# An own tile of VectorE between AND and XOR, and eight tiles made in the prologue

## What was changed

VectorE's own tile of step k + 1 is computed between AND and XOR of step k, and is left out in every fourth step. Two own tiles of each of steps 0 to 3 are made in the prologue, read from the PSUM bank of the rows of head 3. Steps 0 to 3, not 0 to 2, are compared ahead of the loop. ScalarE casts F ahead of G, with compare tiles between. The shares of the engines move: ScalarE from 258 tiles to 267, GpSimd from 228 to 219, VectorE stays at 26. The scaling of s_own reads and writes PSUM first. All sums of group 0 are taken between AND and XOR of step 16.

```diff
@@ -46,7 +46,7 @@
     NEAR = (512 - TJ * HEADS * HC) // (TJ * HEADS)
     NU = 5
     PRE = 3
-    LEAD = 3
+    LEAD = 4
     LAST_WEIGHED = QUADS - 1
     LOAD_AT = {2: 5, 3: 8, 4: 12, 5: 15, 6: 19, 7: 23}
     PITCH = 256
@@ -60,20 +60,24 @@
     MOMENTS = QUADS + 11
     LATE = 16
 
-    FIRST_TILES = (6, 7)
+    FIRST_TILES = (5, 6, 7, 8)
+    FIRST_OWN = (2, 2, 2, 2)
+    OWN_AT = (3, 5, 7, 8, 9, 11, 13, 15)
     EARLY_TILES = 1
     MEANWHILE, MEANWHILE_2 = 1, 2
-    POOL_FIRST, POOL_EARLY = 4, 6
+    POOL_FIRST, POOL_EARLY = 4, 26
 
     def act_tiles(k):
 
         if k < len(FIRST_TILES):
             return FIRST_TILES[k]
-        return 9 - (k % 3 == 0) if k < QUADS else 8 - (k % 4 == 0) if k < STEPS - 3 else 8
+        return 9 if k < QUADS else 8 + (k % 3 == 0)
 
     def dve_tiles(k):
 
-        return 1 if LEAD <= k < STEPS - 3 else 0
+        if k < len(FIRST_OWN):
+            return FIRST_OWN[k]
+        return 1 if k % 4 and k < STEPS - 3 else 0
 
     def units_before(q):
 
@@ -217,6 +221,7 @@
         transposed = sem("transposed")
         act_compared = sem("act_compared")
         pool_compared = sem("pool_compared")
+        own_compared = sem("own_compared")
         step_set = sem("step_set")
         step_done = sem("step_done")
         rest_set = sem("rest_set")
@@ -406,7 +411,17 @@
                 pool.wait_ge(pool_chain, 4)
                 nc.gpsimd.tensor_scalar(shift[:, g], shift[:, g], -1.0, None, ALU.mult).then_inc(shift_set, 1)
 
-            compare(0, tiles(0)[1][:POOL_FIRST])
+            leading = [(k, tile) for k in range(LEAD) for tile in tiles(k)[1]]
+
+            def lead(count):
+
+                for k, tile in leading[:count]:
+                    last = compare(k, [tile])
+                    if tile == tiles(k)[1][-1]:
+                        last.then_inc(pool_compared, 1)
+                del leading[:count]
+
+            lead(POOL_FIRST)
             pool.wait_ge(x_loaded[X_CUTS.index(QUADS // 2)], 16)
 
             half = CHUNK // 2
@@ -414,18 +429,16 @@
             nc.gpsimd.dma_start(edge[:, 0, :, half:], adj[0, :, :, half:]).then_inc(edge_loaded[0], 16)
             for c in range(1, NC):
                 load_edges(c)
-            compare(0, tiles(0)[1][POOL_FIRST:]).then_inc(pool_compared, 1)
-            compare(1, tiles(1)[1]).then_inc(pool_compared, 1)
-            compare(2, tiles(2)[1][:POOL_EARLY])
+            lead(POOL_EARLY - POOL_FIRST)
 
             pool.wait_ge(exps_F_set, 1)
             for m in range(units_before(0)):
                 weigh_F(m)
             for m in units_during(LEAD):
                 weigh_F(m)
-            compare(2, tiles(2)[1][POOL_EARLY:]).then_inc(pool_compared, 1)
             for m in range(units_before(0)):
                 leave_F(m)
+            lead(len(leading))
 
             for k in range(LEAD, STEPS):
                 work = units_during(k)
@@ -545,14 +558,16 @@
                 some = tiles(k)[0]
                 done = 0
                 for n, m in enumerate(work):
+                    first_F(m)
+                    until = (2 * n + 1) * len(some) // (2 * len(work))
+                    compare(k, some[done:until])
                     first_G(m)
-                    first_F(m)
-                    if n + 1 < len(work):
-                        until = (n + 1) * len(some) // len(work)
-                        compare(k, some[done:until])
-                        done = until
-                if k < STEPS - 1:
-                    compare(k, some[done:]).then_inc(act_compared, 1)
+                    done = (n + 1) * len(some) // len(work)
+                    last_compare = compare(k, some[until:done])
+                if work:
+                    last_compare.then_inc(act_compared, 1)
+                elif k < STEPS - 1:
+                    compare(k, some).then_inc(act_compared, 1)
                 else:
                     for blocks in parts(k):
                         compare(k, tiles(k, blocks)[0]).then_inc(act_compared, 1)
@@ -595,16 +610,38 @@
                 dve.wait_ge(rows_psum, n + 1)
                 nc.vector.tensor_copy(s_rows[:, h, g * ROWS:(g + 1) * ROWS], row_bank[n]).then_inc(rows_set[n % 2], 1)
 
+            def tile_steps(k):
+                return sum(dve_tiles(m) > 0 for m in range(k + 1))
+
+            early = [(k, tile) for k in range(len(FIRST_OWN)) for tile in tiles(k)[2]]
+
+            def early_tile():
+
+                k, (h, u, e) = early.pop(0)
+                dve.wait_ge(rows_set[1], HEADS // 2)
+                dve.wait_ge(d_set, k + 1)
+                to, s, dd = compare_operands(k, h, u, e)
+                last = nc.vector.tensor_scalar(to, row_bank[h], dd, 0.0, ALU.add, ALU.max)
+                if not early or early[0][0] > k:
+                    last.then_inc(own_compared, 1)
+
+            def own_tiles(k):
+
+                if k >= STEPS or k < len(FIRST_OWN) or not dve_tiles(k):
+                    return
+                dve.wait_ge(transposed, k + 1)
+                if k >= NS:
+                    dve.wait_ge(step_done, k - NS + 1)
+                for h, u, e in tiles(k)[2]:
+                    to, s, dd = compare_operands(k, h, u, e)
+                    last = nc.vector.scalar_tensor_tensor(to, s, dd, edgeT_u8[k % NT][:, u, :, e], ALU.add, ALU.min)
+                last.then_inc(own_compared, 1)
+
             def take_step(k, n=0):
 
                 dve.wait_ge(transposed, k + 1)
                 if dve_tiles(k):
-                    if k >= NS:
-                        dve.wait_ge(step_done, k - NS + 1)
-                    for h, u, e in tiles(k)[2]:
-                        to, s, dd = compare_operands(k, h, u, e)
-                        last = nc.vector.scalar_tensor_tensor(to, s, dd, edgeT_u8[k % NT][:, u, :, e], ALU.add, ALU.min)
-                    dve.wait_ge(dve_chain, link(last))
+                    dve.wait_ge(own_compared, tile_steps(k))
                 dve.wait_ge(act_compared, k + 1 + n)
                 dve.wait_ge(pool_compared, k + 1 + n)
                 words = words_of(parts(k)[n])
@@ -636,6 +673,8 @@
                     last = nc.vector.tensor_reduce(x_part[:, n:n + 1], xT_sb[:, x_part_cols(n)], AX.X, ALU.max, apply_absolute_value=True)
                 if t == QUADS - 2:
                     parts_taken = link(last)
+                if t in OWN_AT:
+                    early_tile()
                 if t == EARLY:
                     dve.wait_ge(dve_chain, link(nc.vector.tensor_reduce(w_top[:, 0:1], proj[:, 0:D_ALL], AX.X, ALU.max,
                                                                         apply_absolute_value=True)))
@@ -725,10 +764,10 @@
             take_rest(0)
 
             dve.wait_ge(s_own_psum, 1)
+            own_scores = own_bank[:, 0:GROUPS * IB * HEADS].rearrange("p (b h) -> p b h", h=HEADS)
             dve.wait_ge(dve_chain, link(nc.vector.tensor_tensor(
-                s_own[:, :, :], own_bank[:, 0:GROUPS * IB * HEADS].rearrange("p (b h) -> p b h", h=HEADS),
-                top[:, :].unsqueeze(1).to_broadcast([P, GROUPS * IB, HEADS]), ALU.add)))
-            nc.vector.tensor_scalar(s_own[:, :, :], s_own[:, :, :], (SLOPE - 1.0) / STEEP, 0.0, ALU.mult, ALU.min).then_inc(ratio_arg_set, 1)
+                own_scores, own_scores, top[:, :].unsqueeze(1).to_broadcast([P, GROUPS * IB, HEADS]), ALU.add)))
+            nc.vector.tensor_scalar(s_own[:, :, :], own_scores, (SLOPE - 1.0) / STEEP, 0.0, ALU.mult, ALU.min).then_inc(ratio_arg_set, 1)
 
             for k in range(STEPS):
                 work = slot_units(k)
@@ -739,15 +778,13 @@
                 if work:
                     leave_G(work[0])
                 if k == QUADS:
-                    for b in range(SUMS // PER_BANK):
+                    for b in range(BANKS):
                         take_sums(0, b)
                 if len(work) > 1:
                     weigh_G(work[1])
+                own_tiles(k + 1)
                 if k > 0:
                     take_rest(k)
-                if k == QUADS:
-                    for b in range(SUMS // PER_BANK, BANKS):
-                        take_sums(0, b)
                 for n in range(1, len(parts(k))):
                     take_step(k, n)
                     take_rest(k, n)
```

## The program it belongs to

```python
Wh = (h @ W.T).reshape(n, K, OUT_DIM).transpose(1, 0, 2)          # n 8192, K 4, OUT_DIM 32
score_src = jnp.einsum('knd,kd->kn', Wh, a1)[:, :, None]
score_dst = jnp.einsum('knd,kd->kn', Wh, a2)[:, None, :]
e = jax.nn.leaky_relu(score_src + score_dst, NEG_SLOPE)
e = jnp.where((adj == 0)[None, :, :], -jnp.inf, e)
alpha = jax.nn.softmax(e, axis=-1)
h_prime = jnp.einsum('kij,kjd->kid', alpha, Wh)
x = _layernorm(x + h_prime.transpose(1, 0, 2).reshape(n, K * OUT_DIM), axis=-1)
```

## Baseline

| what | value |
|---|---|
| time, median of 3 runs | 246.17 us (246.01 to 246.38) |
| the profiled execution's own time | 247.0 us |
| its span, slowest core | 245.2 us (all cores 241.0 to 245.2 us) |
| VectorE (DVE) busy | 216.6 us, 88% |
| GpSimd (POOL) busy | 203.6 us, 83% |
| ScalarE (ACT) busy | 195.1 us, 80% |
| TensorE (PE) busy, matmuls recorded | 185.0 us, 75% |
| chain that ended last, by engine | DVE 34%, PE 25%, issue 19%, POOL 17% |

### Its profile

The page is one execution under the profiler, slowest core; times in us unless marked ns, Lnnn a source line. Parts: engine busy times, 40 slices in busy tenths (PEclk is TensorE's granted clock), DMA queues, the critical chain, the costliest instruction groups (busy, mean ns, idle before and its releaser), DMA issues.

```text
span 245.2 us, 10385 instructions; the slowest of 8 cores (241.0 to 245.2 us)
## 1 busy us (share of the span) xinstructions
PE 185.0 (75%) x4560; PEld 173.3 (71%) x4560; DVE 216.6 (88%) x232; ACT 195.1 (80%) x340; POOL 203.6 (83%) x305
## 2 busy tenths in 40 slices
PE   4999985876776776477577786595899399989930
PEld 3688765776776776476566786595899399989930
DVE  1276679899999999899899889999999879999995
ACT  2169996899998947999999999999999999800230
POOL 3059999399999984998999899899979999999400
PEclk9999996899999999999999799999599979999995
DMA  6999999700398069400297099059406920000101
GB/s 141 268 317 192 67 85 80 72 11 3 24 82 74 3 53 83 41 5 3 23 84 71 7 86 86 7 48 82 49 3 56 96 31 4 5 3 3 40 11 44
DMA packets 4414, 14.96 MB, mean 61 GB/s; under 512 B 400, under 2 KB 1808, under 8 KB 3472
## 3 DMA queue, kind: packets, MB, share of 16 engines
q0 software_dynamic: 2064, 8.39, 42.2%
q1 hardware_dynamic: 2304, 5.90, 8.4%
HBM read 38.93 MB, written 0.52 MB: 161 GB/s over the span
## 4 chain that ended last, share of the span: by engine, by line
DVE 34%; PE 25%; issue 19%; POOL 17%; DMA 1%; ACT 1%; POOLq 0%; DVEq 0%; ACTq 0%
PE psum L896 13%; DVE kept L611 13%; POOL kept L363 13%; PE psum L816 7%; DVE shared L620 7%; DVE kept L606 4%; PE psum L807 3%; POOL F L377 3%; DVE G L690 2%; DVE psum L683 2%; PE psum L832 2%; POOL wide_F L370 1%; DMA params_sb<-params 1%; DVE sum_F L702 1%; DVE s_own L731 1%
## 5 line engine op out<-in xcount | busy, mean ns | idle before, releaser
L363 POOL TENSOR_SCALAR kept<-s_rows,d_steep 128x512 uint8<-128x512 f32 x228 | 153.6, 688 | 12.4 <-ACT s_rows L464 12.2
L483 ACT ACTIVATE kept<-s_rows,d_steep 128x512 uint8<-128x512 f32 x236 | 146.9, 727 | 0.0
L896 PE MATMUL psum<-G,kept 128*128 128x66 f16 x2048 | 72.3, 197 | 25.1 <-DVE kept L611 17.0
L896 PEld LDWEIGHTS psum<-G,kept 128*128 128x128 fp8e4 x2048 | 68.4, 100 | 27.1 <-issue 26.4
L896 PE MATMUL psum<-F,shared 128*128 128x66 f16 x2048 | 71.5, 196 | 7.2 <-issue 7.2
L611 DVE TENSOR_TENSOR kept<-psum,kept 128x2048 int32<-128x2048 int32 (+1 forms) x33 | 73.4, 2225 | 4.0 <-POOL kept L363 3.3
L896 PEld LDWEIGHTS psum<-F,shared 128*128 128x128 fp8e4 x2048 | 68.6, 99 | 7.9 <-issue 7.8
L620 DVE TENSOR_TENSOR shared<-kept,psum 128x2048 int32<-128x2048 int32 (+1 forms) x33 | 73.2, 2219 | 0.6
L377 POOL TENSOR_TENSOR F<-wide_F,F 128x396 f16<-128x396 f32 (+1 forms) x22 | 19.3, 884 | 9.8 <-ACT F L495 9.8
L832 PE MATMUL psum<-identb,edge 128*128 128x128 bf16 x256 | 20.9, 228 | 7.6 <-DVE shared L620 7.4
L832 PEld LDWEIGHTS psum<-identb,edge 128*128 128x128 bf16 x256 | 15.9, 102 | 9.8 <-DVE shared L620 7.1
(11 more groups left out here) (95 smaller groups left out, 88.5 us busy)
## 6 DMA issues: line engine op xcount, KB each, us to landing
edge<-adj POOLq DMA_DIRECT2D x7, 1024.0 KB, 17.1
shared<-xT SPq DMA_DIRECT2D x7, 512.0 KB, 11.3
edge<-adj POOLq DMA_DIRECT2D x2, 512.0 KB, 17.4
shared<-xT SPq DMA_DIRECT2D x2, 256.0 KB, 5.4
own_xT_sb<-own_xT SPq DMA_DIRECT2D x2, 256.0 KB, 9.1
y<-own_x SPq DMA_DIRECT2D x1, 512.0 KB, 15.7
out<-y SPq DMA_DIRECT2D x1, 256.0 KB, 2.1
out<-y SPq DMA_DIRECT2D x2, 128.0 KB, 1.8
```

Source lines behind the costliest of these rows:

```text
L363: last = nc.gpsimd.tensor_scalar(to, s, 1.0, dd, ALU.mult, ALU.add)
L483: last = nc.scalar.activation(to, s, ACT.Relu, bias=dd)
L896: last = nc.tensor.matmul(acc[n][:, col:col + BC], masks[:, h, u, b * P:(b + 1) * P, e], values[:, q * QB + u * E + e, h].rearrange("p s c ...
```

## Expected

Three engines nearly tied, TensorE close behind in the second half. About 3 us (first half) and 1.5 us (second), s_own and G cancelling: 246.2 - 4.0, about 242.4; with new waits 242.6 us, range 239.5 to 246.6 us.

## On the chip

Change in run time: -1.1%.

The kernel took 243.32 us after the change (median of 4 runs, 242.97 to 244.17), against 246.27 us before (4 runs): a ratio of 0.989, with a 95% interval of 0.985 to 0.993. The profiled execution has a span of 242.4 us on its slowest core, core 2.

What follows compares the result with a forecast made beforehand.

Steps and rivals of the forecast that it cites:

- a little for new waits: End of the sum: an allowance for new waits, from about 242.4 us to the forecast of 242.6 us.
- About 3 us less in the first half, from four own tiles that are gone: First half: four own tiles gone from VectorE, nearly matched by GpSimd's relief, about 3 us less.
- F ahead of G would free only part of GpSimd's waits: First half: the F cast ahead of G frees part of GpSimd's 9.8 us of waits for ScalarE.
- s_own and the later G cancel: VectorE around s_own: scaling from PSUM saves 1.5 us; standing 1 to 2 us longer before subtracting G eats it.
- Of VectorE's 3 us in the second half about half will show: Second half: TensorE close behind lets about half of VectorE's 3 us show, 1.5 us less.
- TensorE close behind, at a low clock: Second half: 419 matmuls in 160:180 where four steps need over 500, granted clock 0.83.
- The strongest way to the other side: Own tile ahead of XOR: step held 0.74 us, transpose asked 2.3 us sooner; near 247.5 us; chance of slower 0.16.

## Afterwards

### Why the prediction was right in its time and wrong in a cause

The forecast was 242.6 us; measured were 243.3 us, 2.95 us less than before. The main causes, by runs with one part alone on the kernel before: casting F ahead of G gave a ratio of 0.990, about 2.5 us less; the eight tiles of the prologue with the new shares 0.993, about 1.7 us less; and the new place of the own tile took 1.8 us back (1.007). Scaling s_own out of PSUM gave 0.998, which may be nothing. The product of these four is 0.988, and the whole change measured 0.989.

That the time came out so near is in part luck. The forecast gave 4.5 us to the tiles, which alone were worth 1.7 us; it gave nothing to the order of the casts, worth 2.5 us, and nothing to the place, which cost 1.8 us. Its sum is also wrong as arithmetic: 3 and 1.5 us are 4.5 and not 4.0 us, and 246.2 less 4.0 is 242.2 and not 242.4; with 4.5 us it gives 241.7, so that "a little for new waits" comes to 0.9 us.

These causes are counted from the kernel before. In the changed kernel, with G cast ahead of F again and all else kept, the ratio was 0.990, so there the order gave nothing that can be measured: steps 1 to 16 took 1.3 us more, but step 1 came 1.8 us sooner.

- **"About 3 us less in the first half, from four own tiles that are gone."** The size was near, 4.2 us at the start of step 16, and the cause was another. The step that failed is that F ahead of G would free only part of GpSimd's waits and get no term of the sum. With that order alone on the kernel before, steps 8 to 16 took 51.0 us instead of 54.1, as they do with the whole change, and VectorE's waits for GpSimd fell from 3.3 us to under 0.7 us. There GpSimd waited for ScalarE's F (9.8 us before, 6.4 us with the order alone), and ScalarE held F back behind G, for which it waited 8.3 us for VectorE. The tiles show in steps 1 to 8, 44.9 us before and 42.7 us with the tiles alone.
- **s_own and the later G cancel.** The mechanism held, the sizes did not cancel. The scaling went from 1.69 to 0.19 us, and the wait for the first G from 0.65 to 3.11 us, 2.5 us more and not 1 to 2, so step 1 came 1.0 us later. With G cast first the wait was still 1.5 us, since ScalarE has nine tiles instead of five to finish ahead of it. With s_own alone the ratio was 0.998, with an interval that holds 1. That GpSimd holds VectorE up there is seen in the ends: before, the scaling ended at 43.49 us and GpSimd's run of three tiles at 43.45 us; with the tiles alone it took 3.85 us and the ends were 45.07 and 45.03 us. The Trainium skill, page "SBUF — State Buffer", section "SBUF: two separate sides", says that a VectorE instruction in a two-port mode and one of GpSimd take a shared pair of ports by an exclusive lock, and that the other stands still for that whole instruction. The traces agree that the scaling stands still beside GpSimd, and the form that reads PSUM took 0.19 us while GpSimd was in the midst of tiles; that the scaling runs in such a mode no run here shows. And the wait did not end with the instruction that GpSimd was in: the 3.85 us went on through five more of them.
- **"Of VectorE's 3 us in the second half about half will show."** On the median core steps 16 to 28 took 68.0 us before and 70.0 us after, so none of it showed there. With the tiles alone they took 66.3 us, so the tiles gave their part. With the own tile put back at the head of AND, and all else as changed, they took 68.1 us, so of the 3.7 us between, the new place took 1.9 us; the rest came with the other parts, and no run says with which.
- **TensorE close behind, at a low clock.** The forecast read the 419 matmuls between 160 and 180 us before as a TensorE near its limit, and that was wrong. It stood still: 3.28 us in the midst of 64 matmuls, and behind that 56 of them took 3.26 us, where 64 take 2.09 us elsewhere. With the four late edge loads of 1 MB left out of the changed kernel, so that it computes the second group of rows with edges of the first, the pauses after 142 us were gone on all cores, steps 16 to 28 took 63.5 us on each, and the kernel 235.7 us, 0.960 of before. So the second half of the changed kernel is bound by pauses of TensorE that the loads bring, and not by its work.
- **The strongest way to the other side** was the own tile ahead of XOR, and it was real: its wait for the transpose comes one XOR (2.3 us) sooner, and XOR stands behind it. Its price was 1.8 us, and not the 5 us or so by which 247.5 us lies over the forecast. With that tile put back at the head of AND, the changed kernel has 0.981 of the time before, instead of 0.989. In the forecast it stood as a rival and should have been a term of the sum, with about 2 us.

What TensorE waits for in a pause can be read from the traces as well. On the eight cores of the changed kernel there are 68 pauses of over 1 us between 42 and 226 us, and they stand at only 13 places in the order of its 4,560 matmuls, the same on every core; the places lie 127 or 128 matmuls apart, or a multiple of that to within one. Each of the 68 ends 2.2 to 3.4 us after a packet of the instructions' DMA queue has started. For the pause of 4.44 us, from 192.22 to 196.66 us on core 2, the DMA queues from 190 to 194.2 us and then from 194.2 to 195.2 us are (packets, MB, share of the 16 engines; q8 brings instructions, q0 the edges):

```profile
q0 software_dynamic: 47, 0.27, 69.4%
...
q8 instruction: 1, 0.02, 5.6%
q0 software_dynamic: 2, 0.00, 0.3%
```

With a place taken every 127 or 128 matmuls (30 stretches on each of 8 cores), the next instruction packet starts 0.7 us after TensorE passes a place, as a median, where no edge load has the DMA engines for most of the time between, and 4.4 us where one has; the first kind is 140 stretches without one pause of over 1 us, the second 100 stretches with 64 (the other four pauses stand at the first place). So TensorE waits for its next instructions, and these wait behind the load. No run changed the fetch alone. The page after counts the queue of the instructions:

```profile
q8 instruction: 36, 0.59, 1.0%
```

That is 36 pieces of 16.4 KB (0.59 MB over 36), and TensorE has 2 x 4,560 instructions, 35.6 times 256. The Trainium skill, page "Runtime: NRT & Kernel Launch", section "Instruction fetch mechanics", says that an engine's instructions are refilled in blocks of 16 KiB, 256 instructions, and that the cost of crossing a block is mostly hidden. The trace agrees with the block. It differs on the cost: beside an edge load, pauses of 2.4 and 4.4 us stand there.

What stays open: no run has the new sums between AND and XOR alone, and none has s_own scaled out of PSUM on top of the tiles. With the tiles alone the scaling took 3.85 us instead of 1.69, so in the changed kernel that part may be worth more than the 0.998 it gave on the kernel before.

### What to carry to other kernels

Where three engines hand units round, look for the one that sets the steps and ask what it waits for: in the kernel before, moving the cast that GpSimd needs ahead of the one that VectorE needs was worth more than eight tiles fewer in the loop, and cost no work. Try it again once the other parts are in, for in the changed kernel the same order gave nothing. Independent work between two dependent instructions saves their gap (0.12 us each here), but an instruction that waits for a third engine holds up all that stands behind it, and here that cost more. And count the matmuls of a step before a gap is put down to missing records.

### What the runs showed of the hardware that was not expected

- TensorE paused 1.0 to 4.7 us in runs of matmuls without any semaphore, during edge loads of 1 MB or just behind them, at places 127 or 128 matmuls apart, and each pause ended 2.2 to 3.4 us after a packet of instructions started. Leaving four such loads out took the changed kernel from 0.989 to 0.960 of the time before, about 7 us.
- Behind a pause matmuls ran slower for a while (56 in 3.26 us, 64 in 2.10 us elsewhere), with a granted clock of 0.50 in 172:176 behind the pause of 3.28 us. A lower clock also came without loads or pauses: 0.84 in 160:180 with a DMA share of 0.01.
- A scaling of 32 elements a partition took 0.19 us from PSUM and 0.72, 1.69 and 3.85 us from SBUF to SBUF, by what GpSimd was in the midst of. It ended about 0.04 us after the end of a GpSimd instruction, but not always of the first one.
